# A recurrent layer and a feed-forward layer over four sequences: column jobs moved ahead of the scans, two weight streams interleaved, a tile's sum handed to GpSimd

### Which function is being tuned?

```python
xn = layernorm(x)
u, gate = split(xn @ W_in.T)                       # 1024 + 1024
u = silu(causal_conv4(u) + conv_b)
dt, B, C = rmsnorm each of split(u @ Wx.T)         # 32 + 16 + 16
delta = softplus(dt @ Wdt.T + dt_bias)
state_t = exp(delta_t * A) * state_(t-1) + delta_t * u_t * B_t   # [1024, 16]
y_t = sum_n state_t[:, n] * C_t[n]
s = ((y + u * D) * silu(gate)) @ W_out.T
g = silu((silu(xn @ w_gate.T) * (xn @ w_up.T)) @ w_down.T)
out = x + s * g
```

### Which lines change?

The slots are laid out anew. In every batch but the first, FFN, the second gate half and the transposes of the next x lie four slots earlier: the first four FFN jobs of a batch run in slots 60 to 63 of the batch before. u's eight jobs and W_down's eleven k-tiles for each of four outputs, now cut into shorter pieces, are interleaved. B's rows for the two halves of a batch are written to two buffers in memory, the first as soon as the dt/B transposes are out. The softplus uses v as its scratch and no longer the tile of x, and two pairs of channels, not one, are made ready in the last two slots. Units 11 to 22 hand tile 2 as well as tile 0 to ScalarE and GpSimd; units 29 and 30 hand over none. Four of the 19 weight splits that batch 0 made are kept from the work ahead of it.

```diff
-S_FFN, S_GATE1, S_XT, S_OUT, S_U, S_DOWN, S_GATE0 = 0, 22, 26, 27, 35, 43, 55
-S_YB1, S_Z1, S_OT, S_YB0, S_SSM, S_DTT, S_Z0 = 1, 5, 36, 40, 48, 54, 57
-S_TAIL_DOWN, S_TAIL_OUT = (36, 44), 53
+N_SPLIT, N_MADE = 19, 15
+LEAD = 4
+Q_FFN, Q_GATE1, Q_XT = 0, 22, 26
+S_OUT = 23
+GATE0_AT = (45, 46, 49, 50)
+U_AT = (31, 32, 34, 35, 37, 38, 40, 41)
+DOWN_AT = {33: (0, range(0, 4)), 36: (0, range(4, 8)), 39: (0, range(8, 11)),
+           42: (1, range(0, 4)), 43: (1, range(4, 8)), 44: (1, range(8, 11)),
+           51: (2, range(0, 3)), 52: (2, range(3, 6)), 53: (2, range(6, 9)), 54: (2, range(9, 11)),
+           55: (3, range(0, 3)), 56: (3, range(3, 6)), 57: (3, range(6, 9)), 58: (3, range(9, 11))}
+DOWN_BANK, DOWN_SILU = (1, 1, 0, 1), {43: 0, 48: 1, 58: 2, 62: 3}
+U_BANK, GATE0_BANK = (2, 0), (2, 0, 1, 2)
+SSM_AT = {47: (0, 1), 48: (2, 3)}
+S_YB1, S_Z1, S_OT, S_YB0, S_SQ, S_DTT, S_Z0 = 1, 5, 32, 36, 52, 53, 54
+S_TAIL_DOWN, S_TAIL_OUT = (33, 41), 50
+def shift(first):
+    return 0 if first else -LEAD
 def handed_over(u):
-    return (0,)
+    return (0, 2) if 11 <= u < 23 else () if u in (29, 30) else (0,)
...
 # load_order: B's rows
-        acts += [(SLOTS - 2.5, "b_rows", 0), (SLOTS - 1.5, "row", UNITS - 1)]
+        acts += [(S_Z0 + 3.5, "b_rows", 0)]
+    after = {("row", 7): "b_half"}
...
-            def write_b(c):
-                sp.dma_start(b_dram, dtB[G:G + N, :]).then_inc(b_out, 16)
-                sp.wait_ge(b_out, (c + 1) * 16)
+            def write_b(q):
+                sp.dma_start(b_dram[q], dtB[G:G + N, :]).then_inc(b_out[q], 16)
...
-                nc.scalar.activation(xio[:, r, :], bank[:, :], ACT.Abs).then_inc(za_done, 1)
+                nc.scalar.activation(v[:, j, :], bank[:, :], ACT.Abs).then_inc(za_done, 1)
...
 # GpSimd, in its loop over the slots
-                    if s == 0:
-                        if not first:
-                            step_size(b, 1)
+                    if s == 0 and first:
                         inputs(b, 1)
...
-                    if s == SLOTS - 1:
-                        step_size(b + 1, 0)
-                        inputs(b + 1, 0)
+                    if s >= SLOTS - 2:
+                        step_size(b + 1, s - SLOTS + 2)
+                        inputs(b + 1, s - SLOTS + 2)
...
 # TensorE, column(s)
+                    if s - q_ffn < 2 * KI:
+                        ffn(b, s - q_ffn)
+                    if s >= SLOTS - LEAD and not last:
+                        ffn(b + 1, s - SLOTS + LEAD)
```

More of the change, by code:

```diff
@@ L47 @@
[L47 to L50, removed]
+RING_FIRST = list(range(OUT0)) + [U0, DOWN0, U0 + 1] + list(range(DOWN0 + 1, GATE0))
+RING_MID = list(range(OUT0, U0)) + list(range(DOWN0, GATE0))
+LAST = list(range(OUT0, U0)) + 2 * [TAIL_DOWN + d for d in range(6)] + [TAIL_OUT + o for o in range(4)]
+N_SPLIT, N_MADE = 19, 15
[3 more added lines that the diff above has]
+GATE0_AT = (45, 46, 49, 50)
@@ new lines, with split_order @@
+SSM_AT = {47: (0, 1), 48: (2, 3)}
[3 more added lines that the diff above has]
+    return 0 if first else -LEAD
+def split_order(first):
+    jobs = [(FFN0 + t, shift(first) + Q_FFN + 2 * t) for t in range(KI)]
+    jobs += [(GATE1 + e, shift(first) + Q_GATE1 + 2 * e) for e in range(2)]
+    jobs = [(k, q, q + 1) for k, q in jobs]
+    jobs += [(U0 + e, U_AT[2 * e], U_AT[2 * e + 1]) for e in range(4)]
+    jobs += [(GATE0 + e, GATE0_AT[2 * e], GATE0_AT[2 * e + 1]) for e in range(2)]
+    return jobs
@@ L54, in handed_over @@
+ORDINAL = {job[0]: o for o, job in enumerate(split_order(True))}
+MADE = [(o, job[0], job[1]) for o, job in enumerate(split_order(True)) if o < N_MADE]
+HI_AT = {q + 1: (o, k) for o, k, q in MADE}
+LO_AT = {q + 2: (o, k) for o, k, q in MADE}
 def handed_over(u):
-    return (0,)
+    return (0, 2) if 11 <= u < 23 else () if u in (29, 30) else (0,)
 OFF = [(u, c) for u in range(UNITS) for c in handed_over(u)]
@@ L75, in dbu_free, with down_done @@
     return 2 * (before + 1)
+def down_done(d):
+    return max(q for q, (e, ts) in DOWN_AT.items() if any(3 * e + t // 4 in (2 * d, 2 * d + 1) for t in ts))
 def load_order(first, last):
-    acts = [(2 * i + 0.5, "row", i) for i in range(UNITS - B_RING)]
+    acts = [(2 * i + 0.5, "row", i) for i in range(UNITS - (B_RING if last else 0))]
     if not last:
-        acts += [(SLOTS - 2.5, "b_rows", 0), (SLOTS - 1.5, "row", UNITS - 1)]
-    used = [(s + 1.5, k) for o, k, s in SPLITS if first]
+        acts += [(S_Z0 + 3.5, "b_rows", 0)]
+    used = [(q + 1.5, k) for o, k, q in MADE if first]
     if not first:
@@ L89, in load_order @@
     else:
-        used += [(S_DOWN + 2 * d + 3.7, DOWN0 + d) for d in range(6)]
+        used += [(down_done(d) + 2.7, DOWN0 + d) for d in range(6)]
     acts += [(t, "used", k) for t, k in used]
-    if not first:
-        acts += [(SPLITS[o - 2][2] + 3.7, "cached", o) for o, k, s in SPLITS if o >= 2 and not (last and k >= U0)]
+    jobs = split_order(first)
+    acts += [(jobs[o - 2][2] + 2.7, "cached", o) for o in range(N_MADE if first else 2, N_SPLIT) if not (last and jobs[o][0] >= U0)]
     if not last:
-        acts += [(S_GATE0 + 3.7, "cached", 1), (S_GATE0 + 5.7, "cached", 0)]
-    after = {}
+        acts += [(GATE0_AT[1] + 2.7, "cached", 1), (GATE0_AT[3] + 2.7, "cached", 0)]
+    after = {("row", 7): "b_half"}
     if not last:
-        after["row", 9] = "x"
+        after["row", 5] = "x"
     else:
@@ L169, in build @@
         w_cache = nc.dram_tensor("w_cache", [N_SPLIT, P, 2, 2, H], fp32, kind="Internal").ap()
-        b_dram = nc.dram_tensor("b_rows", [N, T], fp32, kind="Internal").ap()
+        b_dram = [nc.dram_tensor(f"b_rows{q}", [N, T], fp32, kind="Internal").ap() for q in range(HF)]
         const_in = sem("const_in")
@@ L206, in build @@
         cs_done = sem("cs_done")
-        b_out = sem("b_out")
+        b_out = [sem(f"b_out{q}") for q in range(HF)]
         b_in = [sem(f"b_in{r}") for r in range(B_RING)]
@@ L251, in last_one, with place, slot_of, cached @@
             return isinstance(b, int) and b == NB - 1
+        def place(b, k):
+            if isinstance(b, int) and b == 0:
+                return len(FIRST) + RING_FIRST.index(k)
+            before = len(FIRST) + len(RING_FIRST)
+            return before + (k - OUT0 if last_one(b) and k >= U0 or k < U0 else RING_MID.index(k))
+        def slot_of(b, k):
+            return place(b, k) % W_RING
         def loaded(b, k):
-            before = len(range(k % 2, len(FIRST), 2))
+            value = 16 * (place(b, k) // W_RING + 1)
+            return value if isinstance(b, int) and b == 0 else (b - 1) * (16 * len(RING_MID) // W_RING) + value
+        def cached(b, o):
+            r = o % HI_RING
             if isinstance(b, int) and b == 0:
[L257 to L263, removed]
+                return 16 * len(range(N_MADE + (r != N_MADE % HI_RING), o + 1, 2))
+            before = len([q for q in range(N_MADE, N_SPLIT) if q % HI_RING == r])
+            return 16 * ((b - 1) * len(range(r, N_SPLIT, 2)) + before + o // 2 + 1)
         def split(k):
@@ L319, in used @@
                         sp.wait_ge(dn_ps, b * 3 * KH + 2 * (k - DOWN0) + 2)
[L320 to L327, removed]
+                    ring_of = RING_FIRST if first else RING_MID
+                    if last:
+                        nxt = k - OUT0 + W_RING
+                        if nxt >= len(LAST):
+                            return
+                        nxt = LAST[nxt]
+                    else:
+                        nxt = (ring_of + RING_MID)[ring_of.index(k) + W_RING]
+                    load(slot_of(b, k), nxt)
                 def from_cache(o):
@@ L340, in from_cache @@
                     else:
+                        if first:
+                            for r in range(HI_RING):
+                                sp.wait_ge(wc_out[r], 16 * (2 + len(range(r, min(o - 1, N_MADE), 2))))
                         sp.wait_ge(u_ps, (b + 1) * KD + 2 * (o - GATE1 - 4) + 2)
@@ L470, in hand_dt @@
                     act.wait_ge(z_ps, c * KD)
-                    act.wait_ge(b_out, c * 16)
+                    for q in range(HF):
+                        act.wait_ge(b_out[q], c * 16)
                 nc.scalar.copy(dtB[:, :], bank[0:G + N, :]).then_inc(dtT_done, 1)
@@ L536, in decay @@
                                              scale=apar[:, j, n:n + 1]).then_inc(dA_done, 1)
+                q_ffn, q_gate1, q_xt = [q + shift(first) for q in (Q_FFN, Q_GATE1, Q_XT)]
                 def side(s):
@@ L548, in side @@
                     if JH <= j < KD:
-                        if j == JH:
-                            act.wait_ge(del_done, b * PAIRS + 2)
+                        if j == JH and not first:
+                            act.wait_ge(dBu_done, b * SLOTS)
                         softplus_exp(b, j, pj[3])
@@ L558, in side @@
                             act.wait_ge(yg_done, b * KD)
-                        gate_tanh(b, j, pj[(S_GATE1 + j - JH) % 3])
```

(77 more changed lines are left out.)

229 lines of the change are left out of this document (110 added, 119 removed).

### What does the profiler show before the change?

How to read it: one execution, slowest core, us unless ns; L and a number is a source line. 1 busy time by engine, 2 the same in 40 slices (tenths; PEclk the granted TensorE clock), 3 DMA queues, 4 the chain that set the end, 5 groups by cost and what they waited for, 6 DMA issues and landing times.

```text
span 1242.8 us, 16640 instructions
## 1 busy us (share of the span) xinstructions
PE 1084.8 (87%) x5072; PEld 773.6 (62%) x5072; DVE 1064.2 (86%) x1288; ACT 704.6 (57%) x1125; POOL 975.0 (78%) x510
## 2 busy tenths in 40 slices
PE   5979867679977998997995999998996899999987
PEld 4767646565656786574664787665564678655544
DVE  4478789998778899999786999999877889989985
ACT  4668536675485755465367564656448475545440
POOL 3589998798689898677778898767867889776872
PEclk9979988699987999999996999999997899999988
DMA  4236562341252454334221345434222345244510
GB/s 129 77 127 209 181 230 83 100 164 60 91 198 72 157 204 168 120 110 145 77 94 63 137 175 189 155 117 160 69 85 86 102 153 180 75 136 155 176 59 34
DMA packets 46437, 158.59 MB, mean 128 GB/s; under 512 B 5291, under 2 KB 5547, under 8 KB 37388
## 3 DMA queue, kind: packets, MB, share of 16 engines
q1 hardware_dynamic: 45296, 156.91, 36.9%
q10 hardware_dynamic: 1052, 0.59, 0.2%
HBM read 133.23 MB, written 24.25 MB: 127 GB/s over the span
## 4 chain that ended last, share of the span: by engine, by line
PE 51%; DVE 22%; POOL 12%; issue 12%; ACT 3%; DVEq 1%; DMA 0%; SPq 0%; POOLq 0%; ACTq 0%
PE pj L1013 17%; PE hT L1284 11%; DVE sb_h L952 10%; PE pj L1201 7%; POOL sb_dBu L715 6%; PE pj L1234 6%; DVE sb_yT L879 5%; DVE sb_un L803 3%; PE pj L1262 3%; PE pj L1302 2%; PE pj L1018 2%; PE pj L1031 1%; POOL sb_delta L673 1%; POOL sb_yT L692 1%; POOL sb_v L679 1%
## 5 line engine op out<-in xcount | busy, mean ns | idle before, releaser
L715 POOL TENSOR_TENSOR sb_dBu<-sb_v,sb_bb 128x1024 f32<-128x1024 f32 x256 | 607.4, 2385 | 66.7 <-DVE sb_h L952 60.1
L952 DVE TENSOR_TENSOR_SCAN sb_h<-dA,sb_dBu 128x512 f32<-128x512 f32 x512 | 598.2, 1213 | 58.0 <-ACT dA L535 34.5
L535 ACT ACTIVATE dA<-sb_delta,sb_apar 128x512 f32<-128x512 f32 x512 | 347.7, 689 | 270.2 <-DVE sb_h L952 268.7
L1284 PE MATMUL hT<-sb_ident,sb_h 128*128 128x128 f32 x2048 | 300.6, 290 | 105.9 <-DVE sb_yT L879 85.0
L1284 PEld LDWEIGHTS hT<-sb_ident,sb_h 128*128 128x128 f32 x2048 | 251.1, 149 | 195.2 <-DVE sb_yT L879 61.1
L1013 PE MATMUL pj<-sb_x_hi,sb_w_sp 128*128 128x512 f32 x1208 | 346.9, 411 | 29.1 <-DVE sb_un L803 16.5
L879 DVE SCALAR_TENSOR_TENSOR sb_yT<-hT,sb_cs,sb_yT 128x512 f32<-128x512 f32 x357 | 254.3, 742 | 62.6 <-PE hT L1284 62.4
L1013 PEld LDWEIGHTS pj<-sb_x_hi,sb_w_sp 128*128 128x128 f32 x1208 | 222.3, 194 | 96.2 <-issue 28.3
L692 POOL TENSOR_TENSOR sb_yT<-sb_yT,sb_part 128x512 f32<-128x512 f32 x119 | 152.9, 1285 | 102.7 <-ACT sb_part L627 102.4
L627 ACT ACTIVATE sb_part<-hT,sb_cs_act 128x512 f32<-128x512 f32 x119 | 81.4, 684 | 174.5 <-PE hT L1284 174.4
L1013 PE MATMUL pj<-sb_x_lo,sb_w_sp 128*128 128x512 f32 x604 | 167.8, 401 | 0.0
(11 more groups left out here) (116 smaller groups left out, 817.6 us busy)
## 6 DMA issues: line engine op xcount, KB each, us to landing
sb_w_sp<-w_cache SPq DMA_DIRECT2D x51, 1024.0 KB, 4.8
sb_ring<-w_ring SPq DMA_DIRECT2D x71, 512.0 KB, 3.4
sb_bb<-b_rows SPq DMA_DIRECT2D x128, 256.0 KB, 3.7
w_cache<-sb_w_sp SPq DMA_DIRECT2D x19, 1024.0 KB, 4.8
sb_xio<-x SPq DMA_DIRECT2D x7, 1024.0 KB, 6.7
out<-sb_xio SPq DMA_DIRECT2D x3, 1024.0 KB, 7.5
sb_xio<-x SPq DMA_DIRECT2D x4, 256.0 KB, 3.4
out<-sb_xio SPq DMA_DIRECT2D x4, 256.0 KB, 2.0
```

Of the source, the lines that this page charges most:

```text
L535: nc.scalar.activation(dA[g % 2][:, :], delta[:, j, :], ACT.Exp, scale=apar[:, j, n:n + 1]).then_inc(dA_done, 1)
L715: nc.gpsimd.tensor_tensor(dBu[:, dbu_buffer(s), :, :], v[:, j:j + 2, :], bb[:, i % B_RING, :].unsqueeze(1).to_broadcast([P, 2, T]), ALU.mu ...
L952: nc.vector.tensor_tensor_scan(h[:, i % 2, 2 * part + e, :], dA[g % 2][:, :], dBu[:, dbu_buffer(s), e, :], 0.0, ALU.mult, ALU.add).then_in ...
L1284: done = nc.tensor.transpose(hT[c % H_BANKS][:, j * P:(j + 1) * P], h[:, i % 2, j, c * P:(c + 1) * P], ident[:, :])
```

### What were the times without the change?

| quantity | value |
|---|---|
| median of three runs | 1245.58 us |
| the profiled execution, its own time | 1244.6 us |
| its span | 1242.8 us |
| TensorE busy in matmuls | 1084.8 us (87%) |
| VectorE busy | 1064.2 us (86%) |
| GpSimd busy | 975.0 us (78%) |
| ScalarE busy | 704.6 us (57%) |
| chain that ended last, by engine | PE 51%, DVE 22%, POOL 12%, issue 12% |
| mean granted TensorE clock | 0.933 of full speed |

### What happened to the run time?

The kernel now needs 3.7% less time.

The changed kernel takes 1199.07 us, the median of four runs (1197.69 to 1200.58), against 1244.78 us for the kernel before in the same session (1243.24 to 1247.33). The ratio is 0.9631, 95% interval 0.9608 to 0.9654: 3.7% faster, about 46 us. The prediction said 1206 us.

The account below looks back on a forecast made before the run. No engine bounds the whole batch; TensorE and VectorE take turns. Three boundaries at about 16 us (48), batch 0 and the last batch 3 each, less 14 for tighter waits: 1245.6 - 54 + 14 = about 1206 us, 8 in 10 between 1180 and 1238.

Parts of the forecast that it names:

- TensorE and VectorE take turns as the bound: Middle batch: TensorE busy 263.8 and VectorE 265.8 of 298 us, so no batch in much less than 260 us.
- The 34 us that were to be won: Middle batch: roughly 34 us in which TensorE stands still, about 14.5 at the boundary and 9.5 in u's stretch.
- The boundary, taken at 9 us for each of three: Batch boundary: four FFN jobs fill it, B's rows come early, step sizes start three slots sooner; 9 us a boundary.
- B's rows, which the prediction has the boundary wait for: 27 us at the batch boundary, where the next batch's step sizes and B's rows are waited for.
- The interleaving, taken at 5 us a batch: u's and W_down's stretches: each engine uses the other's free time, winning 5 us of TensorE's 9.5 idle.
- The handed tiles, taken as 7.4 us a batch less on VectorE and worth 2: Tile sums: twelve leave VectorE, two return, 7.4 us a batch less there, 12.9 us more on GpSimd; worth 2 us.
- GpSimd's rise to about 251 us a batch: GpSimd: 12.9 us of added sums lift its 237.7 us a batch to about 251, still under the other engines.
- The strongest way to a slower end: Middle units and boundary: all scans wait for GpSimd, 13 us a batch, interleaving gains nothing; about 1262 us; slower: chance 0.09.
- Batch 0's four saved splits: Batch 0: four splits of 2.39 us saved on GpSimd, of which perhaps 3 us reach the end.
- The last batch, taken at 3 us: Last batch: starts four jobs ahead but stays near VectorE's pace, gaining 3 us.
- The 14 us taken off for tighter waits: Slots 62 and 63, where GpSimd makes two pairs ready, and PSUM banks reused sooner: 14 us of gain lost.
- TensorE's clock: Batch boundary before the change: TensorE works 12.5 of 27 us at a granted clock of 0.65.

Follow-up runs that it names:

- the first version here: Changed kernel with dt and B transposes, step sizes and writing of B's rows three slots later, GpSimd's wait for B's rows left at slot 60: 1230.1 us.

### Why was the prediction right, and where its sizes were off?

The main cause of the gain is that the next batch's step sizes are ready earlier. With dt, B and the step sizes put back by three slots in the changed kernel (one tanh and the waits on B's rows moved with them), it took 1227.9 us in place of 1199.1: 28.9 us, set against a gain of 46. The traces show the stop that this ended: at the boundary of batch 1 the scans waited 9.3 us before the change, 2.6 us after it and 10.9 us with the step sizes put back, and the boundary took 44.4, 37.1 and 43.0 us. The second cause is the interleaving: with u's jobs in one run ahead of W_down, at three PSUM banks, the kernel took 1215.7 us, 16.6 us more. The handed tiles gave at most 2.4 us (1201.5 us without them), within the measurement's uncertainty. These three add up to 47.9 us, each uncertain by about 2; they were undone one at a time, and such parts need not add up. Part of the shorter stop can come from something that no run took apart and the prediction did not name: ScalarE loads its table of functions (1.28 us) twice at a boundary and no longer four times, an estimate of up to 2.6 us for each of three.

- That TensorE and VectorE take turns as the bound, and that the gain had to come out of TensorE's idle time at the boundary and in u's stretch: this held. TensorE's idle time in batch 1 fell from 28.8 to 17.3 us, and the batch by 14.4. The 34 us that were to be won were read from too long a stretch: 298 us (377 to 675 us of the span), while batch 1 runs from 370.0 to 661.4, 291.4 us.
- The boundary, taken at 9 us for each of three: the size was about right. Putting the step sizes back cost 9.6 us a boundary, and the stretch itself got 7.3 us shorter (44.4 to 37.1). The prediction gave one sum for three parts (FFN jobs that fill it, B's rows early, step sizes early), and the weight lies on the last. FFN jobs ahead of the batch, alone on the kernel before, gave 3.7 us in all, and that in the last batch (283.7 us for 287.4): the boundary stayed at 44.6 us with TensorE busier, and the scans waited 8.9 us there. Cutting those four jobs to a twelfth in the changed kernel gave 3.4 us. They fill the hole and do not close it. That the moved FFN jobs also free the slots in which the later work can come early is argued from the layout; no run separates it.
- B's rows, which the prediction has the boundary wait for: in the kernel before no wait for them over 0.3 us lies at a boundary. With the late step sizes, a wait of 7.8 us a boundary for their write could be made 1.6 us, and the kernel got 2 us faster (1230.1 to 1227.9, within the spread), because the next link of the chain, ScalarE's logarithm, held GpSimd for 10.5 us instead. The double write was not tried by itself.
- The interleaving, taken at 5 us a batch: this held, 5.5 us measured.
- The handed tiles, taken as 7.4 us a batch less on VectorE and worth 2: this term was too large. The sums did leave (254.3 to 228.4 us in the two traces), but VectorE's busy time in batch 1 fell by 1.6 us, and the worth was at most 0.6 us a batch (2.4 us over four). One reason is in the section on the hardware: other VectorE instructions got longer.
- GpSimd's rise to about 251 us a batch: it came to 241.9 us from 231.1, and where it stands full (33.06 of 33.60 us in slots 50 to 59) VectorE and TensorE are nearly full too. The strongest way to a slower end, scans that wait for GpSimd everywhere, stayed small: the scans' wait for dBu rose from 22.8 to 29.2 us in the whole span, and their wait for the decays fell from 34.5 to 12.2.
- Batch 0's four saved splits, 3 us beyond the common gain: no sign of it. Batch 0 gained 13.9 us, batch 1 14.4. The last batch, taken at 3 us, gained 6.4.
- The 14 us taken off for tighter waits were too much: this is the term that made the forecast, 40 us, smaller than the 46 measured. It also hid that the terms before it were too large: they came to 54, and the four batches gained 46.6 us in the traces, about 14 for each of the first two and 12 for the third where 16 or more had been added up. So 1206 us is nearer to 1199 than the terms are to their measured sizes, and that is partly luck. The banks are where such a loss would have come: u's jobs back to back on the changed kernel's two banks took 1278.9 us, 63 us more than on three. The interleaving puts three slots between jobs that share a bank, and TensorE's waits for the taps that free one, 16.5 us before the change, came to 12.0 after it. The two pairs that GpSimd makes in slots 62 and 63 show as the one wait of 2.6 us that the scans have left.
- TensorE's clock: before the change the granted clock in the boundary (slot 60 to slot 3) was 0.76, a mix of its 1.2 and 2.4 GHz levels behind stretches in which TensorE stood idle; after it, 1.00. TensorE's busy time fell by 16.4 us with the same matmuls. At the boundary this was no cause of the gain: with the FFN jobs alone ahead on the kernel before, the clock there rose from 0.76 to 0.93 and the boundary took 44.6 us, as before, and with the four jobs cut from the changed kernel the clock fell to 0.78 and the boundary took 36.87 us, not longer than 37.05. The Trainium skill, "TensorE: Matmul & The Clock Gate", section "What's actually happening", says that the throttled level is the default and activity releases it. The trace agrees, since the filled boundary shows 1.00 and the thinned one 0.78.

### What carries over to other kernels?

Where one batch's work feeds the next, find the longest dependent chain that crosses the border (here taps, B and dt, softplus, step sizes) and start that earlier; work that merely fills the hole raises an engine's busy share and leaves the length as it is. Work with different limits (VectorE-heavy u, TensorE-heavy W_down) is worth interleaving, and the distance that this puts between two jobs of one PSUM bank can be worth more than the balance itself: the same order with one bank less cost 63 us. An experiment that delays a chain should move every wait of that chain: the first version here stopped for 7.8 us at a wait for a DMA, and only with that wait moved did the trace show that the logarithm behind it held the chain as long.

### What did the runs show of the hardware?

Tiny VectorE instructions on SBUF took as long here as the GpSimd instructions beside them. These are from the changed kernel's timeline, VectorE and GpSimd around 440 us and around 588 us:

```profile
437.50 2.43 POOL L725 TENSOR_TENSOR sb_v<-sb_delta,sb_un 128x1024 f32<-128x1024 f32 x1
...
438.63 3.62 DVE L832 TENSOR_TENSOR sb_mv<-sb_stats 128x4 f32<-128x4 f32 x1
...
439.84 2.39 POOL L770 TENSOR_TENSOR sb_dBu<-sb_v,sb_bb 128x1024 f32<-128x1024 f32 x1
...
442.18 0.15 DVE L833 TENSOR_TENSOR sb_mv<-sb_stats 128x4 f32<-128x4 f32 x1
```

```profile
587.01 2.50 DVE L870 TENSOR_SCALAR sb_ms<-sb_ms 128x4 f32<-128x4 f32 x1
...
588.18 1.31 POOL L740 TENSOR_TENSOR sb_yT<-sb_yT,sb_part 128x512 f32<-128x512 f32 x1
```

An operation on 128x4 elements took 3.62 us and ended at 442.25, when GpSimd's second instruction ended (439.84 + 2.39 = 442.23); its like right behind it took 0.15 us. The other took 2.50 us and ended at 589.51, with GpSimd's sum (589.49). Over the whole span three such lines (L832, L833, L870), twelve instructions, took 21.9 us, and their like in the kernel before 8.5. That is 13.4 us more, set against the 25.9 that left VectorE with the tile sums. With tile 2 given back to VectorE the three lines still took 16.1 us, so more than half of the increase does not hang on the sums that GpSimd got; that it comes of their place in the new order is not shown. The Trainium skill, "SBUF — State Buffer", section "SBUF: two separate sides", says that VectorE with two SBUF inputs or in a two-port mode shares a port pair with GpSimd as an exclusive lock, and the loser fully blocks. The trace agrees: each of these instructions ended within 0.02 us of GpSimd's, and the one of 3.62 us lasted over the rest of one GpSimd instruction and the whole of the next.

Two PSUM banks in place of three for a job whose bank is read four slots later turned two parallel engines into one chain, 9.2 us a job: with a third bank the kernel took 1215.7 us in place of 1278.9.
